# Making the first attention step's rows inside the embedding of an early-fusion block

### Which function is being tuned?

```python
h = _L0_tok_ref(x, ...)                      # (32, 196, 192): normalized patches times W, plus b
h = jnp.concatenate([h, txt], axis=1)        # (32, 273, 192)
h = h + _L0_attn_ref(_layernorm(h), ...)     # 8 heads of 96, relative positions, feed-forward 768
h = h + _L0_ffn_ref(_layernorm(h), ...)      # 8 experts, 2 of them per row, and a shared one
```

### What does the change do?

The text tokens take the first 77 places of `hs` and the patches follow; the host puts the order right again when it reads the output. The first attention step's rows are then text, which is in `hs` early: they are loaded at tile 30 of the embedding, and their moments, power, shift, normalized rows, transposes and high and low parts are made at tiles 32 to 39, each engine doing its part between its own tiles. The weights are loaded one per tile from tile 8, and split at every third tile from tile 21. Both phases stand in one block, so each engine runs on into the attention; the buffers that both phases share are guarded by waits for the last stores and splits (`over`). TensorE's squares of the last tile stand between the sixth and the seventh projection unit of the first step. The shared expert's weights are loaded by SyncE's `constants`, which waits for the last stores (`over`) and then issues the eleven loads that stood first, after the second step's rows are, and split at the end of step 0.

```diff
+class EmbedEnd:
+    def over(self, eng):
+        for u, count in enumerate(self.stores):
+            eng.wait_ge(self.h_out[u], 16 * count)
+        eng.wait_ge(self.psteps, self.splits)
...
+        LOAD, SPLIT, PACE, REL, WO, ROWS_IN = 8, 21, 3, 26, 45, 30
...
-                if late and n >= NT - len(chunks):
-                    late(n - NT + len(chunks))
+                k, rest = divmod(n - SPLIT, PACE)
+                if late and rest == 0 and 0 <= k < len(chunks):
+                    late(k)
...
-                    sp.dma_start(hs[NPATCH:NTOK].rearrange("b t d -> t b d"), T["txt"]).then_inc(att_in, 16)
+                    sp.dma_start(hs[0:NTXT].rearrange("b t d -> t b d"), T["txt"]).then_inc(att_in, 16)
...
-                for dst, name in loads[2 * (n - NB + 1):2 * (n - NB + 2)] if n >= NB - 1 else []:
+                for dst, name in loads[n - LOAD:n - LOAD + 1] if n >= LOAD else []:
...
+                if n == ROWS_IN:
+                    sp.wait_ge(att_in, 16 * (len(loads) + 2))
+                    sp.dma_start(head.h[:, :, :], step_rows(hs, 0)).then_inc(head.h_in, 16)
...
         @block.scalar
...
+            def early(n):
+                if n == ROWS_IN + 5:
+                    act.wait_ge(head.nm_done, 1)
+                    for t in range(TILES):
+                        for to, of in ((slice(0, D), slice(0, D)), (slice(D, 256), slice(128, D))):
+                            ins = act.activation(head.src[:, t, to], head.h[:, t, of], ACT.Identity,
+                                                 bias=head.nm[:, t:t + 1], scale=head.rstd[:, t:t + 1])
+                    ins.then_inc(head.rows, 1)
+                if n == ROWS_IN + 8:
+                    for k in range(2):
+                        act.wait_ge(head.front_done, k + 1)
+                        act.activation(places.s_rows[2 * k][:, :], head.fr[:, k, 0:ROWS], ACT.Copy).then_inc(
+                            head.front_free, 1)
...
         @block.gpsimd
...
+            def early(n):
+                if n == ROWS_IN + 3:
+                    pool.wait_ge(head.var, 1)
+                    pool.tensor_tensor(head.rstd[:, :], head.ve[:, :], head.mhalf[:, :], ALU.pow).then_inc(
+                        head.rstd_done, 1)
...
         @block.vector
...
+            def early(n):
+                if n == REL:
+                    dve.wait_ge(rel_hi, 1)
...
+                if n == ROWS_IN + 2:
+                    dve.wait_ge(head.h_in, 16)
+                    row_moments(dve, passed, Chain(dve, head.steps, 2), lambda t: head.h[:, t, :], head.bn, head.var,
+                                head.mv, head.ve)
...
+                if n == WO:
+                    dve.wait_ge(att_hi, len(chunks) + 1)
...
         @block.tensor
...
+            def early(n):
+                if n == ROWS_IN + 6:
+                    pe.wait_ge(rel_hi, 2)
+                    pe.wait_ge(head.rows, 1)
+                    for k in range(2):
+                        for t in range(TILES):
+                            m = pe.transpose(head.fr[:, k, 128 * t:128 * t + 128], head.src[:, t, 128 * k:128 * k + 128],
+                                             att.ident[:, :])
+                        m.then_inc(head.front_done, 1)
...
         @block.sync
...
             def step(i, u, front, back, nxt, ra, rb):
                 j, n, r = i - 1, i + 1, i - 2
                 if nxt:
                     wait_alone(sp, src_rows, i + 1, passed)
                     sp.dma_start(h[:, :, :], rows_of(hs, n)).then_inc(h_in, 16)
+                if i == 0:
+                    constants()
...
             def qk_proj(s):
...
                 for k in range(UNITS):
+                    if s == 0 and k == 6:
+                        embed.last_squares()
...
             def first():
-                src_t(0)
-                pe.wait_ge(w_done, 1)
+                pe.wait_ge(embed.psteps, embed.splits)
+                pe.wait_ge(embed.att_hi, (embed.splits - 1) // 2 + 2)
...
+                if i == 0:
+                    act.wait_ge(c_in, 16 * (len(rt.loads) + 5))
+                    for w, k in ((rt.ws_hi, 0), (rt.ws_low, 1), (rt.ws_tail, 2)):
+                        act.activation(w[:, :], raw_s[k], ACT.Copy)
...
             def first():
+                embed.over(dve)
...
-                src_moments(0)
-                src_shift(0)
-                src_lo_of(0)
```

More of the change, by code:

```diff
@@ L103, with row_moments, step_rows, head_rows @@
     pass
+def row_moments(dve, passed, chain, rows, bn, var, mv, ve):
+    for t in range(TILES):
+        ins = dve.bn_stats(bn[:, t, :], rows(t))
+    chain.link(ins)
+    stand(dve, passed)
+    for t in range(TILES):
+        ins = dve.bn_aggr(mv[:, t, :], bn[:, t, :])
+    chain.link(ins)
+    dve.tensor_scalar(ve[:, :], mv[:, :, 1], EPS, None, ALU.add).then_inc(var, 1)
+def step_rows(t, s):
+    return t[bass.ds(s * STEP_TOK, STEP_TOK)].rearrange("b t d -> (b t) d").rearrange("(k p) d -> p k d", p=128)
+def head_rows(ctx, nc):
+    sb, ps, sem = names(ctx, nc)
+    p = Weights()
+    p.h, p.src = sb("h", [128, TILES, D]), sb("src", [128, TILES, 256])
+    p.mhalf, p.bn, p.mv = sb("mhalf2", [128, TILES]), sb("bn", [128, TILES, 6]), sb("src_mv", [128, TILES, 2])
+    p.ve, p.rstd, p.nm = [sb("src_" + n, [128, TILES]) for n in ("ve", "rstd", "nm")]
+    p.fr = ps("fr", [128, 3, 512])
+    p.h_in, p.steps, p.var, p.rstd_done, p.nm_done, p.rows, p.front_done, p.front_free, p.lo = [sem("a_" + n) for n in (
+        "h_in src_steps var_src rstd_src nm_done src_rows front_done front_free src_lo").split()]
+    return p
+class EmbedEnd:
[3 more added lines that the diff above has]
+        eng.wait_ge(self.psteps, self.splits)
 def attention_weights(sb, ident, places):
@@ L180, in embed_phase @@
         raw_o = sb("raw_o", [DQ, HEADS, D])
[L181 to L182 removed]
+        free = 3 * QKV + 3 * HEADS * RELW
+        raw_q = places.at("raw_q", [DQ, HEADS, 256], F32, free)
+        raw_r = places.at("raw_r", [DQ, HEADS, RELW], F32, free + 256 * HEADS)
         acc = ps("acc", [128, NB, 512])
[L184 to L185 removed]
+        pc = head.fr
+        pr = [head.fr[:, 2, :], ps("pr", [128, 512])[:, :]]
         cnt_in, x_zero, x_sq, c0_done = [sem("e_" + n) for n in (
@@ L196, in embed_phase @@
         att_in, att_hi, passed = sem("e_att_in"), sem("e_att_hi"), att.passed
-        block = ctx.enter_context(nc.Block())
+        end = EmbedEnd()
+        end.h_out, end.stores, end.h_done, end.tiles = h_out, [len(range(u, NT, NB)) for u in range(NB)], h_done, NT
         chunks = [(att.w_hi, att.w_lo, att.w_low, slice(c, c + 384), slice(c, c + 384)) for c in range(0, QKV, 384)]
@@ L204, in embed_phase @@
         SQ_COL = D + 2
+        LOAD, SPLIT, PACE, REL, WO, ROWS_IN = 8, 21, 3, 26, 45, 30
+        end.psteps, end.splits, end.att_hi, end.rel_hi = psteps, 1 + 2 * len(chunks), att_hi, rel_hi
         def tiles(eng, body, early=None, late=None):
@@ L242, in early @@
                     sp.dma_start(dst, src).then_inc(att_in, 16)
+                if n == ROWS_IN:
+                    sp.wait_ge(att_in, 16 * (len(loads) + 2))
+                    sp.dma_start(head.h[:, :, :], step_rows(hs, 0)).then_inc(head.h_in, 16)
             tiles(sp, body, early)
-            sp.wait_ge(att_in, 16 * (len(loads) + 2))
+            for n in range(NT - AHEAD, NT):
+                store(sp, n, n % NB)
         @block.scalar
@@ L277, in split @@
                     act.activation(att.wo[:, :, 0:D], raw_o[:, :, :], ACT.Copy).then_inc(att_hi, 1)
[L279 to L283, removed]
+            def early(n):
+                if n == ROWS_IN + 5:
+                    act.wait_ge(head.nm_done, 1)
+                    for t in range(TILES):
+                        for to, of in ((slice(0, D), slice(0, D)), (slice(D, 256), slice(128, D))):
[7 more added lines that the diff above has]
+                            head.front_free, 1)
+            tiles(act, body, early, split)
         @block.gpsimd
         def _(pool):
+            pool.memset(head.mhalf[:, :], -0.5)
             pool.memset(mhalf[:, :], -0.5).then_inc(psteps, 1)
@@ L306, in split @@
                 pool.wait_ge(psteps, 2 * k + 3)
-            tiles(pool, body, None, split)
+            def early(n):
[3 more added lines that the diff above has]
+                        head.rstd_done, 1)
+            tiles(pool, body, early, split)
         @block.vector
         def _(dve):
+            s_hi, s_lo, s_low, s_tail = places.s_rows
+            dve.memset(s_tail[64:128, :].bitcast(F32), 0.0)
             dve.memset(zero[:, :], 0.0).then_inc(x_zero, 1)
@@ L380, in finish @@
                                          ALU.add).then_inc(h_done, 1)
-            tiles(dve, body)
+            def early(n):
+                if n == REL:
+                    dve.wait_ge(rel_hi, 1)
+                    dve.tensor_tensor(att.r_lo[:, :], pr[0], att.r_hi[:, :].bitcast(F32), ALU.subtract)
```

(87 more changed lines are left out.)

41 lines of the change are left out of this document (14 added, 27 removed).

### What does the profiler show before the change?

One profiled execution on the slowest core, in us unless ns is written; L12 is line 12 of the kernel. 1 busy time (PEld: TensorE's weight loads), 2 busy tenths in 40 slices (PEclk: granted clock), 3 DMA queues, 4 the chain that ended last, 5 costly groups with the idle time before them and its releaser, 6 DMA issues. The chain is left out here.

```text
span 1820.1 us, 35140 instructions
## 1 busy us (share of the span) xinstructions
PE 1647.2 (91%) x11986; PEld 1582.6 (87%) x11986; DVE 1245.0 (68%) x3748; ACT 938.0 (52%) x1912; POOL 680.1 (37%) x664
## 2 busy tenths in 40 slices
PE   7899489999999999999999999999998728888884
PEld 5899489999999999999999999999998627787884
DVE  5577446776777777777777777777767755655663
ACT  1334345555655555565555555555654515555553
POOL 0234302233222333322333333232333324887887
PEclk9999699999999999999999999999999859999997
DMA  7865231143222222222222222222224235776775
GB/s 269 258 218 178 58 74 46 45 136 85 49 68 77 68 62 72 68 53 63 77 74 61 70 68 63 53 74 77 65 57 119 77 92 109 126 118 114 121 125 70
DMA packets 199830, 170.98 MB, mean 94 GB/s; under 512 B 88414, under 2 KB 186952, under 8 KB 198984
## 3 DMA queue, kind: packets, MB, share of 16 engines
q1 hardware_dynamic: 161672, 125.83, 25.2%
q0 software_dynamic: 28512, 33.33, 10.6%
q10 hardware_dynamic: 9472, 9.59, 1.7%
HBM read 92.32 MB, written 70.52 MB: 89 GB/s over the span
## 5 line engine op out<-in xcount | busy, mean ns | idle before, releaser
L1667 POOL DMA_INDIRECT out<-m_ys,m_pl x152 | 240.1, 1580 | 82.3 <-issue 43.3
L914 ACT ACTIVATE qk<-fr 128x384 f32<-128x384 f32 x276 | 135.1, 492 | 140.9 <-PE fr L712 140.9
L1081 POOL DMA_INDIRECT m_pay<-pz,idx x138 | 136.9, 992 | 142.0 <-issue 138.5
L1060 POOL TENSOR_TENSOR rstd<-ve,mhalf 128x3 f32<-128x3 f32 x46 | 41.3, 897 | 389.0 <-DVE ve L1142 389.0
L413 PE MATMUL acc<-wk,xb 128*128 128x194 f32 x784 | 144.3, 339 | 8.5 <-DMA xb<-in_xw 7.3
L762 PE MATMUL bk<-wo,o_hi 96*128 96x384 f32 x483 | 143.4, 360 | 0.0
L1386 DVE SCALAR_TENSOR_TENSOR logit<-lg,pos 32x256 f32<-32x256 f32 x276 | 115.8, 420 | 39.4 <-DMA pos<-rel_d 24.3
L749 PEld LDWEIGHTS bk<-bd,v 128*96 128x96 f32 x1104 | 128.9, 164 | 12.8 <-DVE bd L1173 6.3
L413 PEld LDWEIGHTS acc<-wk,xb 128*128 128x128 f32 x784 | 131.9, 195 | 9.1 <-DMA xb<-in_xw 7.6
L749 PE MATMUL bk<-bd,v 128*96 128x128 f32 x1104 | 133.4, 274 | 6.6 <-DVE bd L1173 6.0
L802 PE MATMUL bk<-lin,hT 128*128 128x192 f32 x828 | 138.4, 326 | 0.8 <-ACT hT L918 0.8
(11 more groups left out here) (301 smaller groups left out, 4849.9 us busy)
## 6 DMA issues: line engine op xcount, KB each, us to landing
xb<-in_xw SPq DMA_DIRECT2D x49, 512.0 KB, 4.5
m_pl<-m_pay SPq DMA_DIRECT2D x152, 130.0 KB, 2.5
rel_d<-relp SPq DMA_DIRECT2D x69, 252.0 KB
qk<-qk SPq DMA_DIRECT2D x276, 48.0 KB, 1.8
pos<-rel_d SPq DMA_DIRECT2D x69, 128.0 KB, 5.0
h<-hs SPq DMA_DIRECT2D x23, 288.0 KB, 3.8
hres<-hs SPq DMA_DIRECT2D x23, 288.0 KB, 3.1
out<-hres SPq DMA_DIRECT2D x23, 288.0 KB, 3.0
```

Source lines behind the costliest of these rows:

```text
L914: act.activation(out, inp, func, **kw).then_inc(front_free, 1)
L1081: pool.indirect_dma_start(pay[:, :], bass.IndirectOffsetOnAxis(ap=idx[:, t, slot:slot + 1], axis=0), pz[:, u, t, :], None).then_inc(scat, 16)
L1667: pool.indirect_dma_start(out[:, :], bass.IndirectOffsetOnAxis(ap=pl[:, n % PL, IDX:IDX + 1].bitcast(U32), axis=0), ys[:, n % YS, :], None ...
```

### How fast was the old version?

| what | value |
|---|---|
| median of three runs | 1824.01 us |
| the profiled execution, its own time | 1822.03 us |
| its span in the trace | 1820.1 us |
| TensorE busy | 1647.2 us (91%) |
| VectorE busy | 1245.0 us (68%) |
| ScalarE busy | 938.0 us (52%) |
| GpSimd busy | 680.1 us (37%) |

### What was expected?

The prediction took a chain of latencies across the embedding-attention seam, with TensorE waiting, as the bound. Its terms, 24.3 + 3 + 1 - 1.5 - 1.5, were put at about 25.5 us, so 1798.5 us, range 1792 to 1804.

### What happened to the run time?

The edit saved 0.88% of the run time.

The changed kernel takes 1807.58 us (median of four runs, 1805.77 to 1809.23) against 1823.84 us before on the same chip (four runs, 1822.38 to 1824.49). The ratio is 0.9912, with a 95% interval of 0.9895 to 0.9929: faster by 16.3 us, a little under 1% and clear of the scatter, where 25.3 us had been forecast (1823.84 - 1798.5). The profiled execution took 1809.23 us with a span of 1807.3 us; it is the longest of the four.

The account below looks back on a forecast made before the run.

Parts of the forecast that it names:

- The gap of 26.1 us falls off the path; 24.3 us gained.: Seam between last embedding tile and first projection: the 26.1 us gap goes, 1.54 of transposes and about 0.3 of squares stay.
- tiles that no longer crowd: Last embedding tiles, 3.62 us apart where matmuls need 2.87: splits spread over more tiles may give back 1 us.
- In-order waits may cost bubbles of 1 to 2 us: Middle of the embedding, TensorE busy 50.00 of 50 us: added small work fits, but waits may cost 1 to 2 us.
- Without a pause the first units need not run slowly, some 3 us more.: First projection units after the gap, granted clock 0.68 from 210 to 220 us: without a pause, some 3 us gained.
- SyncE waits for the last stores and issues eleven constant loads before step 0's copies and transfers; I allow 1.5 us more.: First step's query and key copies and relative-position transfers: scores already waited 4.3 us there; 1.5 us more allowed.
- The splits "behind" the projections: After the last embedding tile: projection follows at once, constants and their splits are sent behind it; no cost given for splits.
- Everything later is TensorE's and should shift whole.: Rest of the kernel after the seam: bound by TensorE, so the gain of about 25.5 us should carry through whole.

### Why was the prediction too high by 9 us of gain?

The forecast was 1798.5 us, in a range of 1792 to 1804; the kernel took 1807.58. It was right that the kernel gets faster and why; it was wrong in what SyncE's queue would cost and left out a cost on ScalarE. (Its terms add up to 25.3 us; it wrote about 25.5.) The main cause of the outcome: the first projection of the attention starts 26.9 us earlier (184.68 instead of 211.62 us), and step 0, the attention's first 12 tokens, then takes 12.7 us longer from there to the point where TensorE multiplies its attention weights with its values, the attend matmul (57.6 instead of 44.9), because the work that had stood in the gap, eleven constant loads, the last stores and the splits of the shared expert's weights, was put back into the in-order queues of SyncE and ScalarE, ahead of step 0's own transfers on the one and of the evacuations on the other (ScalarE's copies that take finished projections out of TensorE's buffer). With that work put elsewhere and all else of the change kept, step 0 took 43.1 us and the kernel 1791.68 us.

Point by point:

- **"The gap of 26.1 us falls off the path; 24.3 us gained."** Right, and a little more. With 1 us for tiles that no longer crowd and 1.5 us off for bubbles, 23.8 us had been summed to the first projection; 26.9 were measured. The last two tiles began 3.20 us apart instead of 3.62. TensorE's waits for image tiles in the embedding fell from 7.3 to 3.7 us, which the forecast had not counted; in another run of a variant that leaves the embedding as the change has it they were 6.6, so this part is not steady, and how much of it the change brought is open. In that run the first projection came 24.1 us earlier than before the change, close to what had been summed, and over the seven traces with the changed embedding it came 24.1 to 28.3 us earlier than in the one trace of before; that the term came out above its forecast is in part luck.
- **"In-order waits may cost bubbles of 1 to 2 us" in the embedding.** The size holds: in the stretch from 100 to 150 us, where part of the new work stands, TensorE is busy 47.97 us instead of 50.00, and 1.9 us of that are waits for VectorE.
- **"Without a pause the first units need not run slowly, some 3 us more."** Right in mechanism, too large: the stretch of projections shrank by 1.8 us (21.5 to 19.7), at a granted clock of 1.00 instead of 0.89. The clock then fell anyway in the new pauses: 0.65 in the stretch of scores and 0.72 in the next, where it had been 0.86 and 0.85. The Trainium skill, in "TensorE: Matmul & The Clock Gate", section "What's actually happening", calls the lower level the default and says that activity releases it; the trace agrees, since every slow run of projection matmuls in the stretches of step 0 and step 1 (0.52 us for one that otherwise takes 0.34) stands behind a pause.
- **"SyncE waits for the last stores and issues eleven constant loads before step 0's copies and transfers; I allow 1.5 us more."** This is the step that failed. The mechanism was named, the term was mis-sized: the stretch from the end of step 0's projections to the start of step 1 grew by 10.1 us (10.1 to 20.2), where 1.5 had been allowed. Counted from the first projection, the first logits (scores plus positions) came 8.2 us later (35.2 instead of 27.0). Two numbers on record pointed that way: in the kernel before, the same eleven loads had held SyncE's queue 6.4 us, and the scores already waited 4.3 us for the logits behind the positions, so that chain had no slack to hide a delay. The last three stores, which ScalarE had issued before, now stand in SyncE's queue too. That queue is worked off in order: in the changed kernel the first write of relative positions stood ready at 197.74 us and was issued at 207.64. The chain behind it kept its length (6.37 us from the write to the first load of positions, 6.38 before), so those 9.9 us came through whole. With the eleven loads issued behind the position loads, the attend matmul came 6.5 us earlier; with loads and splits both moved out of the way it came at 47.7 us, and with the last three stores taken off SyncE and the wait for their landing moved to where it is needed, another 4.6 us (the time from the first projection to that matmul fell from 47.7 to 43.1). At the first logits the loads were worth 5.4 us (35.2 to 29.8) and the stores with their landing 4.8 (29.8 to 25.0). With each load cut in two, the same bytes in 22 issues, the first logits came 8.7 us later: the queue is held by the issues, at 0.5 to 0.7 us each, and the delay does not go by the bytes alone. The Trainium skill, in "DMA: Bandwidth & Descriptors", section "Issuing engines are not separate DMA queues", says that issuing from several engines saves only the sequencer's time to initiate a transfer, "which is usually small relative to the DMA itself". Whatever the ratio to the transfers, here that time lay on the path: the queue spent 5.99 us on eleven loads while step 0's transfers stood behind them, and issuing the last three stores from ScalarE was part of what gave 4.6 us back.
- **The splits "behind" the projections were taken to be free.** They were not, and had no term. ScalarE's four splits of the shared expert's weights (1.7 us) stood between step 0's exponential and the evacuation of the first projections of step 1, the next 12 tokens. TensorE paused 2.78 us there and then ran at the lower clock level; the stretch from step 1's first projection to the attend matmul grew by 4.4 us (13.3 to 17.7). With the splits moved ahead of the exponential and nothing else changed it was 13.3 us again, and the kernel took 1802.81 us.
- **"Everything later is TensorE's and should shift whole."** Right within the scatter: from the attend matmul to the end it took 1563.6 us before and 1565.1 after, and 1562 to 1568 over all eight traces.

The sum again, in the two profiled executions: 26.9 + 1.8 - 10.1 - 4.4 = 14.2 us at the attend matmul; the difference of the spans is 12.8 us, since the rest of the changed kernel took 1.5 us longer. The medians differ by 16.3 us: the profiled execution of before lies 1.8 us under its median and that of the changed kernel, the longest of its four, 1.65 over, which makes up the 3.5 us.

Two edits that did not add up show the same thing from the other side: with the loads late and the splits ahead of the exponential together, the attend matmul came at 51.9 us after the first projection, no better than with the loads alone (51.1), since ScalarE waited 16.6 us for the last constant load with the exponential behind it. With the splits placed between step 1's evacuations instead, the two costs added up to 9.9 us (57.6 to 47.7), and the kernel took 1797.50 us, about what had been forecast for the change itself.

### What carries over to other kernels?

Work that leaves a gap has to go into some engine's in-order queue, and there it delays whatever of the next phase stands behind it. So for a seam that is closed, list for each queue, SyncE's and the evacuating engine's first, what is issued between the new start and the first transfer that the next wait needs, and price it by its issues and by the landings that it waits for, not by its bytes alone. Put loads behind the transfers on the chain and short side jobs between evacuations that have slack, and see that neither waits for the other.

### What did the runs show that had not been expected?

- Cutting a load in two did not halve its issue: 22 issues took 14.68 us of SyncE's queue, 0.67 us each, eleven took 5.99, 0.54 each.
- A pause of TensorE can cost more than its length. With the splits moved ahead of the exponential and the pause before the fourth unit of step 1's projections thereby cut from 2.78 to 0.90 us, the stretch around it shrank by 4.4 us, and the granted clock rose from 0.72 to 0.86 in it:

```profile
224.20:237.50 13.30, 12.37 (x60) 12.08 (x61) 9.03 (x15) 5.92 (x12) 2.96 (x2) 0.86 0.14 33
```

  Not every pause does: with each load cut in two, a pause of 1.81 us at the same place was followed by matmuls of 0.33 to 0.34 us at once.

- The embedding's end is less steady with the change than the projections behind it: the first projection came between 183.3 and 187.5 us in the seven traces with the changed embedding, while the stretch of projections was 19.6 or 19.7 us in all of them.
